# Vote totals of a Hough layer: reciprocals on one column of transposed blocks, and other engines for the rounding

**Profiler page.** One profiled execution on the slowest core, in us unless ns is written; L12 is line 12 of the kernel. 1 busy time (PEld: TensorE's weight loads), 2 busy tenths in 40 slices (PEclk: granted clock), 3 DMA queues, 4 the chain that ended last, 5 costly groups with the idle time before them and its releaser, 6 DMA issues.

```text
span 126.6 us, 2634 instructions; the slowest of 8 cores (125.6 to 126.6 us)
## 1 busy us (share of the span) xinstructions
PE 101.5 (80%) x1095; PEld 70.3 (56%) x1095; DVE 72.9 (58%) x144; ACT 50.7 (40%) x94; POOL 20.7 (16%) x51
## 2 busy tenths in 40 slices
PE   6659998630599999799979999999977788897700
PEld 4212497610194999586335999857733336684500
DVE  0024669999457495454449980199047997322480
ACT  0040473000223710434829940295032997732600
POOL 7500001400000000000940000000100000491282
PEclk9999999999559999999999999999999999999995
DMA  3899999999999302999996009910000000000004
GB/s 43 204 292 293 312 298 332 351 321 333 335 337 325 114 12 49 254 302 317 330 333 251 0 5 273 322 72 0 5 5 0 0 0 0 0 0 0 5 8 171
DMA packets 6511, 20.90 MB, mean 165 GB/s; under 512 B 1112, under 2 KB 1504, under 8 KB 6240
## 3 DMA queue, kind: packets, MB, share of 16 engines
q1 hardware_dynamic: 5920, 17.45, 44.2%
q0 software_dynamic: 432, 3.12, 7.5%
q10 hardware_dynamic: 144, 0.13, 0.3%
HBM read 20.17 MB, written 0.52 MB: 163 GB/s over the span
## 4 chain that ended last, share of the span: by engine, by line
PE 49%; DVE 18%; DMA 10%; ACT 8%; issue 6%; SPq 4%; POOL 2%; POOLq 0%; DVEq 0%
PE psum L621 15%; PE psum L694 10%; DMA raw<-votec 10%; PE psum L609 9%; DVE rtot L1118 7%; PE psum L558 4%; ACT devs L976 3%; PE psum L536 2%; PE psum L760 2%; SPq L419 2%; ACT bands L1004 2%; DVE ht L1127 1%; PE psum L527 1%; DVE zst L1138 1%; PE psum L775 1%
## 5 line engine op out<-in xcount | busy, mean ns | idle before, releaser
L609 PE MATMUL psum<-ht,w_rho_r 128*128 128x360 f32 (+1 forms) x72 | 15.4, 366 | 1.7 <-ACT ht L854 1.7
L609 PEld LDWEIGHTS psum<-ht,w_rho_r 128*128 128x128 f32 x72 | 13.4, 211 | 5.1 <-ACT ht L854 4.2
L558 PE MATMUL psum<-ring,rT 128*128 128x160 f32 (+7 forms) x96 | 12.3, 281 | 1.6 <-DVE ring L1096 1.6
L694 PE MATMUL psum<-tiles,zT 128*128 128x288 f32 (+9 forms) x84 | 13.0, 314 | 0.0
L694 PEld LDWEIGHTS psum<-tiles,zT 128*128 128x128 f32 x84 | 12.0, 189 | 1.5 <-issue 0.8
L536 PE MATMUL psum<-rT 128*128 128x512 f32 x37 | 11.5, 425 | 1.5 <-DVE X L1255 1.4
L558 PEld LDWEIGHTS psum<-ring,rT 128*128 128x128 f32 x96 | 11.4, 191 | 1.9 <-issue 1.8
L895 ACT ACTIVATE z<-psum,vec 128x360 f32<-128x360 f32 x8 | 4.5, 563 | 16.0 <-DVE zst L1138 16.0
L527 PE MATMUL psum<-X,wto 128*32 128x512 f32 x32 | 8.5, 597 | 2.3 <-DMA X<-x 2.3
L621 PE MATMUL psum<-pad,w 32*32 32x512 f32 x288 | 10.3, 598 | 0.0
L1255 DVE SCALAR_TENSOR_TENSOR X<-psum,vec,X 128x1024 f32<-128x1024 f32 x8 | 9.8, 1279 | 0.6 <-PE psum L744 0.6
(11 more groups left out here) (162 smaller groups left out, 146.7 us busy)
## 6 DMA issues: line engine op xcount, KB each, us to landing
X<-x SPq DMA_DIRECT2D x8, 512.0 KB, 11.8
early_piece<-rest SPq DMA_DIRECT2D x4, 512.0 KB, 17.3
piece_raw<-rest SPq DMA_DIRECT2D x4, 512.0 KB, 8.2
piece_votes<-rest SPq DMA_DIRECT2D x4, 512.0 KB, 14.0
piece_z<-rest SPq DMA_DIRECT2D x3, 512.0 KB, 7.2
tiles<-votet POOLq DMA_DIRECT2D x1, 1084.0 KB, 14.0
tiles<-votet POOLq DMA_DIRECT2D x1, 1082.0 KB, 18.7
tiles<-votet POOLq DMA_DIRECT2D x1, 880.0 KB, 10.6
```

Of the source, the lines that this page charges most:

```text
L558: mm = nc.tensor.matmul(bank[HOUGH_BANKS[c]][:, a * NA:b * NA], rT[:, l, k, g, :], votes_of(ring, c, k), start=(k == 0 and l == 0), stop=( ...
L609: mm = nc.tensor.matmul(o[:, :, c0:c0 + CSEG + pads], w_rho_r[:, wl, s, :], ht4[:, hl, b, :, CZ - CSEG - pads:CZ], start=(first and s == 0 ...
L694: return nc.tensor.matmul(bank[NR * g + r][:, :].rearrange("p (y x) -> p y x", x=WW)[:, y0:y1, x0:x1], zT[:, g, c, l, w, :, :].rearrange(" ...
```

**Old kernel.**

| what | value |
|---|---|
| time, median of 3 runs | 129.92 us (129.83 to 131.27) |
| the profiled execution: its time, its span on the slowest core | 128.41 us, 126.6 us |
| TensorE busy | 101.5 us (80%) |
| VectorE busy | 72.9 us (58%) |
| ScalarE busy | 50.7 us (40%) |
| VectorE's reciprocals of 128x480 in the chain that ended last | 9.5 us (7% of the span) |
| the maximum ahead of each reciprocal (128x480, VectorE) | 0.65 us |
| TensorE busy in 26.0 to 32.5 us, granted clock | 0.40 us, 0.90 |
| TensorE busy in 32.5 to 40.0 us, granted clock | 6.96 us, 0.63 |
| TensorE busy in 40.0 to 46.0 us, granted clock | 6.00 us, 1.00 |

**Reference program.**

```
y     = conv1x1(x, W_to, b_to)                                   # 8 images, 32 channels, 1024 pixels
total = max(vote.sum(axis=0), 1)                                 # one number for each (rho, angle)
ht    = einsum('bcp,pq->bcq', relu(y), vote) / total             # Hough transform, q = (89 rho, 30 angles)
z     = conv(ht, W_filt, 9 taps along rho) + b_filt
z     = relu(batchnorm(z))                                       # statistics over all 8 images
iht   = einsum('bcq,pq->bcp', z, vote) / 32
h2    = conv3x3(concat(y, iht)); yy = conv1x1(h2)
x1    = batchnorm(x + yy)                                        # then a Haar block with two gates, and + x1
```

**Patch.** The totals are summed from the votes as they land, half by half, ahead of the Hough products of the same half. Each row of 480 totals is transposed in 32x32 blocks. As all partitions hold the same row, column 0 of each transposed block holds 32 different totals, one per partition: maximum and reciprocal act on 128x15, and a second transpose reads each column 32 times over and writes the row of 480 reciprocals. ScalarE rounds all six half chunks. Totals of chunks 1 and 2 move to banks 6 and 7. The tile votes are queued once the last image of x has landed. In the second group, copies and differences for two images come ahead of the read-out and the statistics of the filter before.

```diff
+        tot_t = at("tot_t", [128, CROWS // 32, 32], F32, r_q + 4 * B * ZSEG)
+        rec = new("rec", [128, NCH, CROWS // 32])
...
-            pool.wait_ge(sem(f"votes_in{NCH - 1}_1"), 16)
+            pool.wait_ge(sem(f"x_in{B - 1}"), 16)
...
-            def vote_totals(c):
-                if c == 0:
-                    pe.wait_ge(sem("ones_half_ok"), 1)
-                else:
-                    pe.wait_ge(sem("y_sb"), c)
-                for k in range(KP):
+            def vote_totals(c, half):
+                pe.wait_ge(sem(f"votes_in{c}_{half}"), 16)
+                for k in range(KH * half, KH * half + KH):
                     a, b = KEPT[c][k]
                     mm = nc.tensor.matmul(bank[TOTAL_BANKS[c]][:, a * NA:b * NA], ones_half[:, :],
-                                          votes_of(ring, c, k).bitcast(BF16)[:, 1::2], start=(k == 0), stop=(k == KP - 1),
+                                          votes_of(raw, c, k).bitcast(BF16)[:, 1::2], start=(k == 0), stop=(k == KP - 1),
...
             for c in range(NCH):
-                hough(0, c, 0)
-                vote_totals(c)
+                if c == 1:
+                    pe.wait_ge(sem("rT_lo"), 2)
+                for half in range(2):
+                    vote_totals(c, half)
+                    hough(0, c, 0, range(KH * half, KH * half + KH))
                 hough(0, c, 1)
-            warm_ones(WARM_SPREAD, RT_BANKS[1])
+            pe.wait_ge(sem("ht_norm"), 1)
+            warm_ones(WARM_SPREAD, TOTAL_BANKS[0])
             spread(0)
...
-            round_votes(*ROUND_ACT[0])
             rT_hi(0)
             rT_hi(1)
-            round_votes(*ROUND_ACT[1])
+            for c in range(NCH):
+                round_votes(c, 0)
+                round_votes(c, 1)
             y_to_pad(0)
             y_to_pad(1)
-            round_votes(*ROUND_ACT[2])
...
             z_out(2)
+            ht4_hi(4)
+            ht4_hi(5)
             z_out(3)
-            ht4_hi(J)
-            for b in range(J + 1, B):
-                ht4_hi(b)
-                z_out(b - 1)
-            z_out(B - 1)
+            ht4_hi(6)
+            ht4_hi(7)
+            for b in range(J, B):
+                z_out(b)
...
             def total_of(c):
                 dve.wait_ge(sem("total_ps"), c + 1)
-                link(V.tensor_scalar(rtot[:, c, :], bank[TOTAL_BANKS[c]][:, 0:CROWS], 1.0, None, ALU.max))
-                link(V.reciprocal(rtot[:, c, :], rtot[:, c, :]))
+                link(V.transpose(tot_t[:, :, :].rearrange("p b n -> p (b n)"), bank[TOTAL_BANKS[c]][:, 0:CROWS]))
+                link(V.tensor_scalar(rec[:, c, :], tot_t[:, :, 0], 1.0, None, ALU.max))
+                link(V.reciprocal(rec[:, c, :], rec[:, c, :]))
+                link(V.transpose(rtot[:, c, :], rec[:, c, :].unsqueeze(2).to_broadcast([128, CROWS // 32, 32])))
...
+            ht4_lo(4)
+            ht4_lo(5)
             z_stats(3)
-            ht4_lo(J)
-            ht4_lo(J + 1)
+            ht4_lo(6)
+            ht4_lo(7)
             for b in range(J, B):
                 z_stats(b)
-                if b + 2 < B:
-                    ht4_lo(b + 2)
```

More of the change, by code:

```diff
@@ L153 @@
 Y_BANKS, RT_BANKS = (4, 5), (6, 7)
-HOUGH_BANKS, TOTAL_BANKS, SPREAD_BANKS = (0, 1, 2), (3, 4, 5), (4, 5, 6, 7)
+HOUGH_BANKS, TOTAL_BANKS, SPREAD_BANKS = (0, 1, 2), (3, 6, 7), (4, 5, 6, 7)
 Z_BANKS = (3, 0, 3, 3, 0, 1, 2, 3)
@@ L163 @@
 ACT_FIRST = 2
-ROUND_ACT = ((0, 0), (1, 0), (2, 0))
-ROUND_DVE = ((0, 1), (1, 1), (2, 1))
 assert NPIECE == len(SLOTS)
@@ L341, in votes_of @@
             return buf[:, KOFF[c][k]:KOFF[c][k] + (b - a) * NA]
[L343 to L347, removed]
         def flag_of(engine):
@@ L438, in _ @@
             sp.dma_start(w2t[:, :], ins["w2_t"]).then_inc(sem("l1_in"), 16)
-            sp.wait_ge(sem("votes_r_act"), len(ROUND_ACT))
-            sp.wait_ge(sem("votes_r_dve"), len(ROUND_DVE))
+            sp.wait_ge(sem("votes_r"), 2 * NCH)
+            sp.wait_ge(sem("total_ps"), NCH)
             sp.wait_ge(sem("looked"), NCH)
@@ L547, in transposes_r, with hough @@
                         mm.then_inc(sem("rT_ps"), 1)
-            def hough(g, c, l):
-                for k in range(KP):
+            def hough(g, c, l, ks=range(KP)):
+                for k in ks:
                     if l == 0 and k % KH == 0:
@@ L553, in hough @@
                         if g == 0:
-                            wait_rounded(pe, c, k // KH)
+                            pe.wait_ge(sem("votes_r"), 2 * c + 1 + k // KH)
                     if l == 1 and k % KH == 0:
@@ L562, in hough @@
                     mm.then_inc(sem("hough_ps"), 1)
-            def vote_totals(c):
-                if c == 0:
-                    pe.wait_ge(sem("ones_half_ok"), 1)
-                else:
-                    pe.wait_ge(sem("y_sb"), c)
-                for k in range(KP):
+            def vote_totals(c, half):
+                pe.wait_ge(sem(f"votes_in{c}_{half}"), 16)
+                for k in range(KH * half, KH * half + KH):
                     a, b = KEPT[c][k]
                     mm = nc.tensor.matmul(bank[TOTAL_BANKS[c]][:, a * NA:b * NA], ones_half[:, :],
-                                          votes_of(ring, c, k).bitcast(BF16)[:, 1::2], start=(k == 0), stop=(k == KP - 1),
+                                          votes_of(raw, c, k).bitcast(BF16)[:, 1::2], start=(k == 0), stop=(k == KP - 1),
                                           skip_group_check=True)
-                mm.then_inc(sem("total_ps"), 1)
+                if half:
+                    mm.then_inc(sem("total_ps"), 1)
             def spread(g):
                 pe.wait_ge(sem("ht_norm"), NCH * (g + 1))
[L580 to L583, removed]
+                pe.wait_ge(sem("y_sb"), 2 * g + 2)
                 for j in range(J):
@@ L634, in _ @@
             warm_ones(WARM_RT, TOTAL_BANKS[0])
+            pe.wait_ge(sem("ones_half_ok"), 1)
             for c in range(NCH):
-                hough(0, c, 0)
-                vote_totals(c)
+                if c == 1:
[3 more added lines that the diff above has]
+                    hough(0, c, 0, range(KH * half, KH * half + KH))
                 hough(0, c, 1)
-            warm_ones(WARM_SPREAD, RT_BANKS[1])
+            pe.wait_ge(sem("ht_norm"), 1)
+            warm_ones(WARM_SPREAD, TOTAL_BANKS[0])
             spread(0)
@@ L909, in round_votes @@
                 act.wait_ge(sem(f"votes_in{c}_{half}"), 16)
-                copy(half_of(ring, c, half), half_of(raw, c, half)).then_inc(sem("votes_r_act"), 1)
-            round_votes(*ROUND_ACT[0])
+                copy(half_of(ring, c, half), half_of(raw, c, half)).then_inc(sem("votes_r"), 1)
             rT_hi(0)
             rT_hi(1)
-            round_votes(*ROUND_ACT[1])
+            for c in range(NCH):
+                round_votes(c, 0)
+                round_votes(c, 1)
             y_to_pad(0)
             y_to_pad(1)
-            round_votes(*ROUND_ACT[2])
             act.wait_ge(sem("w_rho_in"), 16)
@@ L1085, in look @@
             def look(c):
-                dve.wait_ge(sem("votes_r_act"), c + 1)
-                dve.wait_ge(sem("votes_r_dve"), c + 1)
+                dve.wait_ge(sem("votes_r"), 2 * c + 2)
+                dve.wait_ge(sem("total_ps"), c + 1)
                 low = raw[:, CHOFF[c]:CHOFF[c + 1]].bitcast(U16)[:, ::2]
@@ L1092, in look @@
                                        accum_out=rest[:, c:c + 1]).then_inc(sem("looked"), 1)
-            def round_votes(c, half):
-                dve.wait_ge(sem(f"votes_in{c}_{half}"), 16)
-                V.tensor_copy(half_of(ring, c, half), half_of(raw, c, half)).then_inc(sem("votes_r_dve"), 1)
             def relu_y(i):
@@ L1144, in _ @@
             relu_y(1)
-            round_votes(*ROUND_DVE[0])
             rT_lo(0)
             rT_lo(1)
[L1148 to L1152, removed]
+            for c in range(NCH):
                 total_of(c)
```

**After the run.** The edit saved 8.5% of the run time.

The kernel after takes 118.5 us (median of 4 runs, 118.31 to 118.67) against 129.88 us before: ratio 0.915, 95% interval 0.909 to 0.921, so 8.5% faster. The profiled execution took 118.58 us, with a span of 116.8 us on its slowest core, against 128.41 us and 126.6 us before. The two profiled executions thus differ by 9.8 us in span, 1.6 us less than the medians: the profiled execution of before was quicker than its four timed ones (128.74 to 131.27 us). In some executions the cores of one die show a lower clock and take over 1% longer; the ratios leave these out, and the trace of the kernel before with more warming products is of such an execution (cores 4 to 7).

A forecast was written before the change was run, and what follows sets the result against it. The prediction took VectorE to bound the first group's Hough stage. From 129.9 us it subtracted 7.4 for the spread's earlier start, 1.9 for clock and 1.0 for the second half's order, giving 119.6 us, range 118.0 to 122.0.

The forecast's parts named there:

- The size of one chunk's reciprocals: First group's Hough stage on VectorE: maximum and reciprocal between two block transposes, 1.8 us per group of angles instead of 3.8.
- The start of the spread: End of the first group's Hough stage: spread begins at about 25.0 us instead of 32.55, counted as 7.4 us earlier.
- the last votes' arrival: First group's Hough stage: last votes landed by 21.6 us, starting the chain of rounding 0.91, products 1.7 and multiplication 0.66.
- VectorE's own sequence: First group's Hough stage: VectorE's work ends at about the same time as the chain from the votes, about 25.0 us.
- The clock: First group's spread and filter products: without the long idle time, about 2 us return; 1.9 us in the forecast sum.
- The second group's order: Second half: copies for the next images ahead of the z read-out take 0.8 to 1.3 us of waits from TensorE.
- What was feared: Late tile votes, or half clock holding through the second half, give all gain back, 130 us; within 2%: 0.03.
- The images for the second group: X for the second half: 2.1 MB at some 330 GB/s after 21.6 land at about 28.3 us, needed by 29.7.
- The sum: Whole kernel: 129.9 less 7.4, 1.9 and 1.0 gives 119.6 us; everything later moves along unchanged.

**Why the prediction was right, and which step of it was not.**

**The main cause.** The gain is the 128x480 reciprocals made small. VectorE worked without a pause through three maxima and three reciprocals of 3.15 us, while TensorE, done with its Hough products, idled 6.15 us. With nothing but the block transposes put into the kernel before, the kernel took 122.8 us (ratio 0.951) and the median start of the spread over the cores fell from 31.5 to 26.1 us. With everything but the transposes it took 127.3 us (ratio 0.987), and the median start was 31.2 us. The rest of the change is worth 1.3% without the transposes and 3.6% with them. Its effect on the first group was tested for ScalarE's rounding; the earlier totals were not tested alone.

**The size of one chunk's reciprocals** was put at 1.8 us from a transpose of 0.71 us and two small operations of 0.2 us; it measured 1.89 us (0.68, 0.18, 0.25 and 0.68 us with short gaps). The VectorE page of the Trainium skill ("VectorE: DVE Perf Modes", The three transpose paths) says that this engine's transpose turns each 32x32 block by itself and is no transpose of 128 rows. This kernel agrees and lives from it: the totals stand alike on all partitions, so a block's own column is all it needs, at 0.68 us for 480 columns.

**The start of the spread was put too early.** The prediction had it at about 25.0 us and 7.4 us earlier (32.55 - 25.0 would be 7.55), from the last votes' arrival at 21.6, their rounding, twelve products and the multiplication, and said that VectorE's own sequence ends at about the same time. It started at 26.00 us on the profiled core, 6.55 us earlier, and in the median over the eight cores it moved from 31.5 to 25.6 us. The votes were not late: ScalarE had rounded the last of them at 20.87 us, 1.6 us earlier than assumed. What the prediction left out is TensorE's own queue. The first row of totals was complete at 18.22 us, because its second half stood behind products that waited for ScalarE's rounding. From there TensorE worked without a pause and completed the third row at 23.33 us; VectorE began to transpose it at 23.37, and 1.89 us of reciprocals and 0.66 us of multiplication stand behind that. VectorE's rounds began 2.53 and 2.58 us apart, against 2.49 us in the kernel with the transposes alone, where the totals lay ready. So both engines set the start, within some 0.1 us of each other. The last Hough products were ready 0.6 us before the last reciprocals; by these figures, an estimate, a faster VectorE alone could still gain about that much.

**The clock** was put at about 2 us. On the profiled core the spread took 0.61 us less and the filter products 1.57 us less, 2.2 us together. The granted clock was 0.50 from 32 to 38 us before and 1.00 after. Two experiments show that the idle time is the cause. With warming products, whose results nobody reads, in the wait of the kernel before, 1.35 us of idle time were left. The spread then took 0.90 us on all eight cores and the filter products 3.3 us on five of them, where the kernel before had none, and the ratio was 0.989 (0.980 to 0.998). On three cores of one die the clock still fell during the filter products. And in the kernel after with half of the rounding back on VectorE, on three of eight cores the clock fell behind 1.2 to 1.8 us of idle time, and with three warming products in that time, nothing else changed, it fell on none and the kernel took 119.75 instead of 120.7 us. The TensorE page of the Trainium skill ("TensorE: Matmul & The Clock Gate", Part 1: The HAM clock gate) says that the rate of the array's clock follows how busy the array has recently been; the granted clock of 0.50 behind 6.15 us of idle time and 1.00 behind 0.46 us agrees. The transposes alone left 1.7 to 2.2 us of idle time, and six of eight cores still had slow filter products. With all the changes TensorE idles for just 0.46 us and keeps its clock on all eight.

**ScalarE's rounding** had no term of its own in the sum. It is worth 2.2 us here by the medians and 2.5 by the ratios (120.7 us with half of it back on VectorE), about 1.2 us of wait and 1 us of clock, because VectorE had almost no slack and each cast on it lengthens the wait.

**The second group's order**, copies for the next images ahead of read-out and statistics, was put at 0.8 to 1.3 us. With the old order put back into the kernel after, the chain of waits is 1.24 us longer there, and the whole kernel took 1.8 us more by the medians (120.26 us), 2.2 by the ratios; the rest is not placed.

**What was feared did not come.** The images for the second group were put at 28.3 us (21.6 us plus 2.1 MB at 330 GB/s would be 28.0). They had landed at 27.2 us, ahead of their use at 30.6, and the tile votes, queued 5.6 us later than before, kept nothing waiting: the products that read them were 12.89 us long in both chains and began 9.65 us earlier (68.97 to 59.32 us).

**The sum.** 6.55 us of start, 2.18 of clock and 1.22 of order (8.72 us at the second Hough products, 9.94 at the first 3x3 product) give 9.95 us; the profiled executions differ by 9.8 us. In medians over the eight cores the start moved by 5.9 us, spread and filter products shrank by 2.5 and the span by 9.7, which leaves 1.3 for the order. The prediction's terms gave 10.3 us, 119.6 us in all: the start 0.85 us too large on the profiled core, clock and order together 0.5 us too small, so part of the closeness is errors that offset one another. The median was 118.5 us, 11.4 us less than before. For the last 1.6 us no term of the sum stands. They lie between the profiled execution of the kernel before, whose slowest core took 126.6 us, and its other executions: in fourteen of them, timed beside the experiments, the slowest core took 126.9 to 127.9 us. Its cores differ more from one another in most of these than those of the kernel after, and the slowest counts. Why they do was not traced and stays open.

**What to carry to other kernels.**

When all partitions hold the same row, an operation that is slow per column is cheaper on one column of transposed blocks: two transposes cost 1.4 us, the reciprocal fell from 3.15 to 0.25 us and the maximum from 0.65 to 0.18. Where one engine's unbroken work makes TensorE wait, price the wait and the clock together: here half of the rounding cost 1.2 us of wait and 1 us of clock. Look also at when the other engine delivers, since it may bind right behind. And order copies that the next product needs ahead of read-outs that only a later statistic needs.

**What the runs showed of the hardware.**

The clock fell behind idle times of TensorE far shorter than the 6 us of the kernel before, on some cores and not on others of the same execution. The idle time is that ahead of the spread; the spread is 32 products on 32x32 tiles in 0.9 us (1.5 us at the lower clock), followed by another wait of 0.5 us; a core is counted where its 18 filter products took over 4 us instead of 3.3:

| kernel | idle time ahead of the spread, eight cores | cores with slow filter products |
|---|---|---|
| after | 0.45 to 0.46 us | 0 |
| half of the rounding on VectorE, idle time filled | 0.51 us or less | 0 |
| before, with warming products | 1.35 to 1.36 us, less on core 6 | 0 of cores 0 to 3; 3 of cores 4 to 7 |
| half of the rounding on VectorE | 0.82 to 1.76 us | 3 |
| transposes alone | 1.70 to 2.24 us | 6 |
| all but the transposes | 5.69 to 6.19 us | 8 |
| before | 6.13 to 6.15 us | 8 |

The idle time alone does not decide it: with half of the rounding on VectorE, one core kept its clock after 1.73 us while another lost it after 1.23 us. What does was not settled.

A reciprocal of 128x480 took 3.15 us where a maximum of the same shape took 0.65 us, almost five times as long; on 128x15 the two took 0.25 and 0.17 to 0.18 us.
